# Turning six chunks of the next entry but one in slots 9 to 15, with the first pair's product a slot earlier

## The chip, the cores and the metric

The kernel runs on one core of a Trainium2 chip. The metric is the device time of one execution in microseconds (us), lower is better. The profile shows one further execution, with engines PE (TensorE), DVE (VectorE), ACT (ScalarE), POOL (GpSimd) and SP (SyncE, which here only issues transfers).

## What is computed

Eight entries of x, each 512 x 2048 in float32, have each an adapter number `id`. With xf the rows of an entry:

```
Bx   = xf @ B[id].T                      # 512 x 16
c    = Bx @ A[id].T                      # 512 x 2048, conditioning
r    = softmax(c @ gate_w.T)             # 512 x 8, routing
out  = ((c * (r @ in_scale)) @ sign(weight).T) * (r @ out_scale) + bias
x    = x + out
```

All of c has rank 16 and r has 8 columns, so the kernel works with p, the 128 products of a row's 16 Bx and 8 routing values, and with M, a 128 x 2048 matrix that is made from A[id], in_scale and sign(weight) once per adapter. Then the large product is p @ M.

## The kernel before

Entries are sorted by adapter on the chip, so that equal adapters follow each other. `isnew` says whether an entry's adapter differs from the one before it. With these inputs entries 0, 2, 4 and 6 need a new M and the others don't. After a long start (reading and turning the signs of the weight, M and p for entry 0), `body(k)` runs for the eight entries. Python unrolls it. Each engine has its own program; they meet in semaphores.

A body has 16 slots, s = 4 q + t: q is a quarter of 512 output columns and t a tile of 128 rows. For entry k a slot does: PE the matmul of the output scale into `ps_oscale` (L1104, one bank), ACT the evacuation of it into `scaled` (L655), PE the matmul p @ M into `ps_pre` (L1106, two instructions, three banks), DVE the multiplication of the two (L869) and the addition to x (L860). SP stores an output in halves of two row tiles per quarter (L304), and then, in the same queue, loads the same place with entry k+2 (`refill`, L308, L352 to L355).

In the same slots entry k+1 is prepared. Its 16 column chunks are turned by PE into `ps_x_T` (`transpose_x`, L885 to L894, four transposes each, two banks by turns) and evacuated by ACT into `x_T` (L533, 12 buffers). POOL adds the bias to rows whose chunks are all turned (L456). After eight chunks `product_x` (L896) multiplies them by the adapter's and the gate's weights (L901), in two groups per entry. Then come the fold (L909), the softmax on DVE, which is spread over slots 7 to 11 (`SOFT`), and `transpose_pr` in slot 14 (`PTR`), which ACT evacuates into `p_T` and `r_T`. In bodies where entry k+1 has a new adapter, 16 x 2 matmuls per quarter make its M (`product_m`, L915, in the slots with t = 1, 2, 3 at L1115, the last of them ahead of slot 15); POOL, ACT and DVE prepare its left side for entry k+2.

The tables `FIRST` (L232) and `SECOND` (L233) say which chunk is turned in a slot: those of FIRST ahead of the slot's matmuls (L1094), those of SECOND behind them (L1107). Numbers from 16 on mean chunks 0, 1, ... of entry k+2, in bodies with `ahead2` (0 to 5). Body 6 has only those under 16, body 7 none. ACT evacuates in the same places (L643 and L661). `GROUP` (L236) says in which slot, ahead of all else, a group's product stands. The waits that the text speaks of: a chunk whose number is a multiple of four waits for both halves of its quarter of x (L1084, L1087, then L888), every chunk waits until its bank of `ps_x_T` is free (L890), the scale's matmul waits for the evacuation of the slot before (L1103), and in slots with t = 1 PE waits for the evacuation of the slot's own scale ahead of `product_m` (L1113), whether a product follows or not.

SP's order in a body is: store (0,0), store (0,1), load (0,0), store (1,0), load (0,1), store (1,1), load (1,0), and so on, the load of a half behind the store that comes after its own; each load waits for the landing of the store of its half (L354).

Of the kernel before, what the change touches and what calls it, by code (L numbers as in the profile page):

```python
# [25 lines left out]
def adaln_ffn(nc, x, ids, lora_a, lora_b, weight, bias, gate_w, ics, ocs, out):  # L26
# [3 lines left out]
    C = H // P  # L30
# [3 lines left out]
    CQ = C // Q  # L34
# [21 lines left out]
    with ExitStack() as ctx:  # L56
# [172 lines left out]

        FIRST = {1: 5, 2: 7, 3: 9, 4: 11, 5: 13, 6: 15, 11: 16, 12: 17, 13: 18, 15: 19}  # L232
        SECOND = {0: 4, 1: 6, 2: 8, 3: 10, 4: 12, 5: 14}  # L233
        assert sorted([*FIRST.values(), *SECOND.values()]) == list(range(CQ, C + CQ))

        GROUP = {3: 0, 7: 1}  # L236
        FOLD = 7
        TAKE = FOLD + 1
        PTR = UN - 2
# [15 lines left out]
        def bank(k, s):  # L255
            return k.at(UN, s) % NPRE
# [3 lines left out]
        def dve_tiles(s):  # L260

            return sum(i % T not in POOL_TS for i in range(s + 1))
# [4 lines left out]
        def os_bank(ahead, s):  # L267

            return psM[:] if not ahead and s % 2 else psOs[:]

        def unit(table, s, ahead, ahead2):

            u = table.get(s)
            return None if u is None or not (ahead if u < C else ahead2) else u
# [247 lines left out]
        def _(act):  # L522
# [3 lines left out]
            def evac_x(e, u):  # L526

                n = C * e + u
                act.wait_ge(xtr_done, n + 1)
                if n >= XTB:  # L530

                    act.wait_ge(bx_done, (n - XTB) // GQ + 1)
                nc.scalar.activation(xT[:, n % XTB], psT[:, u % 2, :].rearrange("p (t n) -> p t n", t=T), ACT.Copy).then_inc(xT_ok, 1)  # L533
# [4 lines left out]
            def exps(count):  # L538
                act.wait_ge(exp_in, count)
                nc.scalar.activation(ex[:], ex[:], ACT.Exp).then_inc(exp_ok, 1)  # L540

            def evac_acc(count):

                act.wait_ge(bx_done, count)
                nc.scalar.activation(accs, psA, ACT.Copy).then_inc(acc_ok, 1)  # L545
# [23 lines left out]
            def evac_m0(q):  # L569
                act.wait_ge(m_done, q + 1)  # L570
                evac_m(0, q, psM2[q % 2]).then_inc(m_ok, 1)
# [59 lines left out]
            act.wait_ge(ostack_in, 16 * K2 // E)  # L631
            evac_pr(0, 1, psR0)
            evac_m0(Q - 1)
            for u in (2, 3):
                evac_x(1, u)

            def body(k, ahead, ahead2):
                new = news[k.k + 1] if ahead else None
                for s in range(UN):
                    q, t = divmod(s, T)  # L640
                    if ahead and s == FOLD:
                        evac_acc(k.at(G, 2 * G))
                    u = unit(FIRST, s, ahead, ahead2)  # L643
                    if u is not None:
# [14 lines left out]
                    if ahead and s == FOLD + 2:  # L659
                        exps(k.at(1, 2))  # L660
                    u = unit(SECOND, s, ahead, ahead2)  # L661
                    if u is not None:
# [219 lines left out]
        def _(pe):  # L882
            mm = nc.tensor.matmul

            def transpose_x(u, par, loaded, free):  # L885

                if loaded is not None:
                    pe.wait_ge(x_in[par][u // CQ], 2 * loaded)  # L888
                if free is not None:
                    pe.wait_ge(xT_ok, free)  # L890
                for t in range(T):
                    i = nc.tensor.transpose(psT[:, u % 2, t * P:(t + 1) * P], xb[:, par, t, u * P:(u + 1) * P],  # L892
                                            ident[:])
                i.then_inc(xtr_done, 1)  # L894

            def product_x(e, grp):  # L896

                pe.wait_ge(xT_ok, C * e + GQ * (grp + 1))
                for c in range(GQ * grp, GQ * (grp + 1)):
                    jj = c % CQ  # L900
                    i = mm(psA[jj * CT:(jj + 1) * CT, :], bcur[:, e % 2, c, :],  # L901
                           xT[:, (C * e + c) % XTB].rearrange("p t n -> p (t n)"), start=(c < CQ), stop=(c >= C - CQ))
                i.then_inc(bx_done, 1)
# [15 lines left out]
            def transpose_pr(ready, free, psR=psR):  # L919
                pe.wait_ge(rp_ok, ready)  # L920
                if free is not None:
                    pe.wait_ge(xT_ok, free)
                for t in range(T):
                    nc.tensor.transpose(psP[:, t, :], pn[:, t].rearrange("p r e -> p (r e)"), ident[:])  # L924
                for t in range(T):
                    i = nc.tensor.transpose(psR[0:K2, t, :], rparts[:, t].rearrange("p i j e -> p (i j e)"), identb[:])
                i.then_inc(pr_done, 1)
# [66 lines left out]

            def transpose_x1(*chunks):
                for u in chunks:
                    transpose_x(u, 1, 16 if u == 0 else None, C + u - 1)

            def first_m(*parts):

                for n in parts:
                    q, t = divmod(n, T)
                    if t == 0:
                        pe.wait_ge(wt_ok, T * (q + 1))
                        if q == 0:
                            pe.wait_ge(bt_ok, 2)
                    if q == 0:
                        pe.wait_ge(glow_ok, t + 1)
                    if t == 0 and q >= 2:
                        pe.wait_ge(m_ok, q - 1)  # L1010
                    i = product_m(q, range(t * CQ, (t + 1) * CQ), 0, psM2[q % 2])
                    if t == T - 1:
                        i.then_inc(m_done, 1)
# [41 lines left out]
            first_m(14)  # L1055
            transpose_pr(2, None, psR0)
            first_m(15)
            transpose_x1(2, 3)
            pe.wait_ge(m_ok, Q)
            pe.wait_ge(ostack_in, 16 * K2 // E)  # L1060

            def body(k, ahead, ahead2):
                def wait_pre(s):


                    u = s - NPRE
                    if ahead or u < 0:
                        pe.wait_ge(out_ok, k.at(UN, OSB + u + 1))
                    elif u % T in POOL_TS:
                        pe.wait_ge(mul_done, k.at(UN, OSB + u + 1))  # L1070
                    else:
                        pe.wait_ge(out_ok, k.at(UN, OSB + dve_tiles(u)))

                def slots(new):
                    for s in range(UN):
                        q, t = divmod(s, T)
                        sl = slice(q * QW, (q + 1) * QW)

                        def transpose(table):
                            u = unit(table, s, ahead, ahead2)  # L1080
                            if u is None:
                                return
                            if u < C:
                                loaded = k.half(16, 16 + 16 * k.par) if u % CQ == 0 else None  # L1084
                                transpose_x(u, 1 - k.par, loaded, k.at(C, C + u - 1))
                            else:
                                loaded = k.half(16, 32) if u == C else None  # L1087
                                transpose_x(u - C, k.par, loaded, k.at(C, C + u - 1))

                        if ahead and s in GROUP:  # L1090
                            if GROUP[s] == 0:
                                pe.wait_ge(bcur_ok, k.at(3, 6))
                            product_x(k.k + 1, GROUP[s])
                        transpose(FIRST)  # L1094
                        if ahead and s == PTR:
                            transpose_pr(k.at(2, 4), k.at(C, 2 * C + CQ - 1) if ahead2 else None)
                        if ahead and s == UN - 1:
                            with pe.If(new == 1):
                                product_m(q, M_CHUNKS[t], 1 - k.par)
                        if s == 0:  # L1100
                            pe.wait_ge(pT_ok, k.at(1, 1))
                            pe.wait_ge(rT_ok, k.at(1, 1))
                        pe.wait_ge(oscale_ok, k.at(UN, s + 1 if ahead or s < 2 else s))  # L1103
                        mm(os_bank(ahead, s), rT[:, k.par, t, :], oparts[:, sl], start=True, stop=True).then_inc(os_done, 1)  # L1104
                        wait_pre(s)
                        mm(psPre[:, bank(k, s)], pT[:, k.par, t, :], m[:, sl], start=True, stop=True).then_inc(pre_done, 1)  # L1106
                        transpose(SECOND)  # L1107
                        if ahead and t >= 1 and s < UN - 1:
                            if s == 1:
                                pe.wait_ge(glow_ok, k.at(Q, 2 * Q))  # L1110
                            if t == 1:

                                pe.wait_ge(oscale_ok, k.at(UN, s + 2))  # L1113
                            with pe.If(new == 1):
                                product_m(q, M_CHUNKS[t], 1 - k.par)  # L1115
                        if ahead and s == FOLD:
                            fold_tiles(k.at(1, 2), 1 - k.par)

                slots(news[k.k + 1] if ahead else None)
# [25 lines left out]
```

## Time and profile before

| | before |
| --- | --- |
| median of 3 runs | 403.9 us (403.79 to 404.02) |
| profiled execution | 403.67 us, its span 401.8 us |
| PE busy | 376.1 us, 94% of the span |
| POOL busy | 249.1 us, 62% |
| DVE busy | 212.1 us, 53% |
| ACT busy | 211.5 us, 53% |
| mean granted clock of PE | 0.989 |

The span goes from the first to the last instruction, the time of an execution is about 1.9 us more. Busy times of PE are those of matmuls that overlap each other, so an item's cost is best read as the distance between its start and the next one's. A line of the order of time has the start (us from the span's start), the duration of the merged run, engine, line, operation and tiles, the count, and in brackets the idle time before it with what released it. The engine's name with a q (SPq) is its queue of issued transfers.

### The profile page before, as it was taken

The numbers are of one execution on the slowest core, as the hardware profiler recorded it, in microseconds if no ns is written. First come the engines' busy times: TensorE is split into PE (matmuls) and PEld (weight loads), VectorE is DVE, ScalarE is ACT, GpSimd is POOL, SyncE is SP. The second block draws the span as 40 slices with busy tenths as digits, with TensorE's granted clock in tenths as the row PEclk, the third lists the DMA queues.
The fourth block names the chain that finished last, engine by engine and source line by source line (L and its number), as shares of the span: only waits on it lengthen the run. The fifth ranks groups of instructions, "written<-read, shape, count | busy, mean of one in ns | idle before, by whom it ended". The sixth has DMA issues, their size and how long they took to land.

```text
span 401.8 us, 6363 instructions
## 1 busy us (share of the span) xinstructions
PE 376.1 (94%) x1998; PEld 202.1 (50%) x1998; DVE 212.1 (53%) x407; ACT 211.5 (53%) x356; POOL 249.1 (62%) x240
## 2 busy tenths in 40 slices
PE   2868989999999999999999999999999999999894
PEld 2735554555555445555555445554555455554341
DVE  5543223256962355256952354356943354457995
ACT  1666886465753334465844234466835234565452
POOL 3351024999989533099999432199999341299263
PEclk9979999999999999999999999999999999999999
DMA  8999996917884555367986464377885364373465
GB/s 262 413 408 413 408 403 193 365 65 208 273 248 170 151 156 159 104 211 223 273 245 193 118 186 130 104 219 249 255 251 181 106 209 143 93 232 112 158 259 212
DMA packets 39919, 88.00 MB, mean 219 GB/s; under 512 B 3642, under 2 KB 4794, under 8 KB 37562
## 3 DMA queue, kind: packets, MB, share of 16 engines
q1 hardware_dynamic: 39850, 87.40, 66.0%
q8 instruction: 20, 0.33, 0.3%
q10 hardware_dynamic: 32, 0.13, 0.1%
q14 instruction: 17, 0.14, 0.1%
HBM read 53.67 MB, written 33.55 MB: 217 GB/s over the span
## 4 chain that ended last, share of the span: by engine, by line
PE 84%; ACT 7%; DMA 4%; issue 3%; DVE 1%; SPq 1%; ACTq 0%; DVEq 0%
PE ps_m L915 24%; PE ps_pre L1106 24%; PE ps_x_T L892 13%; PE ps_p_T L901 7%; PE ps_oscale L1104 6%; DMA x_rows<-in_L_ffn_weight_dram 4%; ACT scaled L559 3%; PE ps_pre L915 3%; ACT scaled L655 2%; PE ps_p_T L909 2%; PE ps_pre L934 1%; ACT x_T L533 1%; PE ps_oscale L934 1%; PE ps_p_T L924 1%; ACT r_T L552 1%
## 5 line engine op out<-in xcount | busy, mean ns | idle before, releaser
L456 POOL TENSOR_TENSOR x_rows<-x_rows,bias_rows 128x512 f32<-128x512 f32 x128 | 157.9, 1280 | 10.6 <-DMA bias_rows<-in_L_ffn_bias_dram 10.6
L869 DVE TENSOR_TENSOR ps_pre<-ps_pre,scaled 128x512 f32<-128x512 f32 x120 | 83.6, 697 | 133.1 <-ACT scaled L655 94.1
L1106 PE MATMUL ps_pre<-m_rows,p_T 128*128 128x512 f32 x256 | 130.9, 592 | 0.4 <-DVE x_rows L860 0.4
L533 ACT ACTIVATE x_T<-ps_x_T 128x512 f32<-128x512 f32 x128 | 73.5, 597 | 92.7 <-PE ps_x_T L892 92.2
L915 PE MATMUL ps_m<-sign_w_T,g_parts 128*128 128x512 fp8e4 x448 | 105.9, 384 | 1.5 <-DVE sign_w_T L726 0.8
L655 ACT ACTIVATE scaled<-ps_oscale 128x512 f32<-128x512 f32 x120 | 71.7, 597 | 36.5 <-PE ps_oscale L1104 36.4
L860 DVE TENSOR_TENSOR x_rows<-ps_pre,x_rows 128x512 f32<-128x512 f32 x120 | 82.8, 690 | 3.2
L892 PEld LDWEIGHTS ps_x_T<-ident,x_rows 128*128 128x128 f32 x512 | 60.3, 140 | 43.5 <-issue 34.3
L482 POOL TENSOR_TENSOR g_parts<-g_full,g_parts 128x512 f16<-128x512 f32 x24 | 27.9, 1161 | 82.9 <-ACT g_parts L524 82.9
L892 PE MATMUL ps_x_T<-ident,x_rows 128*128 128x128 f32 x512 | 73.1, 274 | 0.9 <-ACT x_T L533 0.3
L915 PEld LDWEIGHTS ps_m<-sign_w_T,g_parts 128*128 128x128 f16 x448 | 42.9, 99 | 59.7 <-issue 16.6
L429 POOL TENSOR_TENSOR g_full<-a_cols,in_scale_entry 128x512 f32<-128x512 f32 x32 | 42.1, 1326 | 31.3 <-DVE g_parts L731 27.8
L1106 PEld LDWEIGHTS ps_pre<-m_rows,p_T 128*128 128x128 f32 x256 | 48.9, 191 | 10.3 <-issue 2.0
L1104 PE MATMUL ps_oscale<-out_scale_stack,r_T 72*128 72x512 bf16 x120 | 45.8, 381 | 1.3 <-ACT scaled L655 0.6
L559 ACT ACTIVATE scaled<-x_rows 128x2048 fp8e4<-128x2048 f32 x16 | 30.4, 1916 | 5.1 <-DMA x_rows<-in_L_ffn_weight_dram 3.1
L901 PE MATMUL ps_p_T<-x_T,bx_logit_weights_now 128*32 128x512 f32 x256 | 30.8, 598 | 0.0
L1104 PEld LDWEIGHTS ps_oscale<-out_scale_stack,r_T 72*128 72x128 bf16 x120 | 12.2, 102 | 26.1 <-ACT scaled L655 12.7
L524 ACT ACTIVATE g_parts<-g_full 128x512 f16<-128x512 f32 x32 | 20.1, 628 | 0.0
L517 POOL TENSOR_TENSOR x_rows<-x_rows,scaled 128x512 f32<-128x512 f32 x8 | 10.1, 1267 | 13.1 <-DVE scaled L869 13.1
L726 DVE COPY sign_w_T<-ps_oscale 128x1024 f16<-128x1024 f16 x8 | 5.5, 690 | 20.7 <-PE ps_oscale L934 20.7
L915 PE MATMUL ps_pre<-sign_w_T,g_parts 128*128 128x512 fp8e4 x64 | 15.0, 379 | 0.8 <-DVE sign_w_T L726 0.8
L545 ACT ACTIVATE p_rows<-ps_p_T 128x512 f32<-128x512 f32 x8 | 4.8, 600 | 19.6 <-PE ps_p_T L901 19.6
(114 smaller groups left out, 184.6 us busy)
## 6 DMA issues: line engine op xcount, KB each, us to landing
x_rows<-in_x_dram SPq DMA_DIRECT2D x64, 512.0 KB, 5.2
out_dram<-x_rows SPq DMA_DIRECT2D x62, 512.0 KB, 3.6
x_rows<-in_L_ffn_weight_dram SPq DMA_DIRECT2D x16, 1024.0 KB, 11.6
a_cols<-in_L_cond_A_dram SPq DMA_DIRECT2D x1, 1024.0 KB, 6.4
m_rows<-in_L_cond_B_dram SPq DMA_DIRECT2D x1, 1024.0 KB, 10.2
bias_rows<-in_L_ffn_bias_dram SPq DMA_DIRECT2D x1, 1024.0 KB, 9.6
out_dram<-x_rows SPq DMA_DIRECT2D x4, 256.0 KB, 2.6
out_scale_stack<-p_T SPq DMA_DIRECT2D x9, 32.0 KB
```

The lines of the kernel that those rows point to most:

```text
L429: nc.gpsimd.tensor_tensor(gtmp[:, grp % 2].rearrange("p c (r e) -> p c r e", e=E), cols.unsqueeze(3).broadcast_to([P, CQ, R, E]), icsb[:]. ...
L456: nc.gpsimd.tensor_tensor(xs, xs, biasb[:, q * QW:(q + 1) * QW], ALU.add).then_inc(xbias_ok, 1)
L533: nc.scalar.activation(xT[:, n % XTB], psT[:, u % 2, :].rearrange("p (t n) -> p t n", t=T), ACT.Copy).then_inc(xT_ok, 1)
L559: nc.scalar.activation(sgn[:, w % 2, :], xb[:, 1, w % 4, :], ACT.Sign, saturate=False).then_inc(sign_ok, 1)
L655: nc.scalar.activation(scaled[:, s % OSB, :], os_bank(ahead, s), ACT.Copy).then_inc(oscale_ok, 1)
L860: V.tensor_tensor(xs, psPre[:, bank(k, s)], xs, ALU.add).then_inc(out_ok, 1)
L869: V.tensor_tensor(to, pre, by, ALU.mult).then_inc(mul_done, 1)
L892: i = nc.tensor.transpose(psT[:, u % 2, t * P:(t + 1) * P], xb[:, par, t, u * P:(u + 1) * P], ident[:])
L901: i = mm(psA[jj * CT:(jj + 1) * CT, :], bcur[:, e % 2, c, :], xT[:, (C * e + c) % XTB].rearrange("p t n -> p (t n)"), start=(c < CQ), stop ...
L915: i = mm(to, g[:, par, part, c, :], wt8[:, c // 2, c % 2, q * QW:(q + 1) * QW], start=(c == 0 and part == 0), stop=(c == C - 1 and part == 1))
L1104: mm(os_bank(ahead, s), rT[:, k.par, t, :], oparts[:, sl], start=True, stop=True).then_inc(os_done, 1)
L1106: mm(psPre[:, bank(k, s)], pT[:, k.par, t, :], m[:, sl], start=True, stop=True).then_inc(pre_done, 1)
```

## The change

The number of chunks that are turned before body 0 starts, or of entry k+2 in body k, becomes a name, `LEAD`, and is 6 where it was 4. FIRST and SECOND hold chunks 6 to 21 instead of 4 to 19. Chunk 7 is turned in slot 1, 8 behind slot 1's matmuls, 9 in slot 2, 10 behind slot 2's matmuls, 11 in slot 3. Nothing is turned behind the matmuls of slot 3, nor ahead of those of slot 4. Slots 9 to 13 and 15 turn chunks 16 to 21, which belong to entry k+2, where slots 11, 12, 13 and 15 turned 16 to 19. The first group's product stands in slot 2 instead of 3. At the start chunks 4 and 5 of entry 1 are turned too.

```diff
-        FIRST = {1: 5, 2: 7, 3: 9, 4: 11, 5: 13, 6: 15, 11: 16, 12: 17, 13: 18, 15: 19}
-        SECOND = {0: 4, 1: 6, 2: 8, 3: 10, 4: 12, 5: 14}
-        assert sorted([*FIRST.values(), *SECOND.values()]) == list(range(CQ, C + CQ))
-
-        GROUP = {3: 0, 7: 1}
+
+        LEAD = 6
+        FIRST = {1: 7, 2: 9, 3: 11, 5: 13, 6: 15, 9: 16, 10: 17, 11: 18, 12: 19, 13: 20, 15: 21}
+        SECOND = {0: 6, 1: 8, 2: 10, 4: 12, 5: 14}
+        assert sorted([*FIRST.values(), *SECOND.values()]) == list(range(LEAD, C + LEAD))
+
+        GROUP = {2: 0, 7: 1}
...
-            for u in (2, 3):
+            for u in range(2, LEAD):
                 evac_x(1, u)
...
-                    transpose_x(u, 1, 16 if u == 0 else None, C + u - 1)
+                    transpose_x(u, 1, 16 if u % CQ == 0 else None, C + u - 1)
...
-            transpose_x1(2, 3)
+            transpose_x1(2, 3, 4, 5)
...
-                                loaded = k.half(16, 32) if u == C else None
+                                loaded = k.half(16, 32) if u % CQ == 0 else None
...
-                            transpose_pr(k.at(2, 4), k.at(C, 2 * C + CQ - 1) if ahead2 else None)
+                            transpose_pr(k.at(2, 4), k.at(C, 2 * C + LEAD - 1) if ahead2 else None)
```

## Rows read from the trace of the kernel before

**Rows 1.** Stretches: body 1 and body 2; length, then busy us of each engine.

```profile
111.50:169.50 58.00, 57.76 (x289) 29.42 (x289) 24.24 (x45) 23.05 (x44) 30.50 (x28) 1.00 0.55 168
169.50:201.00 31.50, 30.75 (x162) 16.95 (x162) 23.36 (x44) 21.95 (x42) 30.45 (x28) 1.00 0.76 226
```

**Rows 2.** PE in order of time, short body 2, slots 1 to 14.

```profile
171.47 0.38 PE L1104 MATMUL ps_oscale<-out_scale_stack,r_T 72*128 72x512 bf16 x1
...
173.72 0.38 PE L1104 MATMUL ps_oscale<-out_scale_stack,r_T 72*128 72x512 bf16 x1
...
181.58 0.38 PE L1104 MATMUL ps_oscale<-out_scale_stack,r_T 72*128 72x512 bf16 x1
...
188.63 0.38 PE L1104 MATMUL ps_oscale<-out_scale_stack,r_T 72*128 72x512 bf16 x1
...
189.71 0.38 PE L1104 MATMUL ps_oscale<-out_scale_stack,r_T 72*128 72x512 bf16 x1
...
191.03 0.39 PE L1104 MATMUL ps_oscale<-out_scale_stack,r_T 72*128 72x512 bf16 x1
...
195.15 0.60 PE L892 MATMUL ps_x_T<-ident,x_rows 128*128 128x128 f32 x4
195.58 0.38 PE L1104 MATMUL ps_oscale<-out_scale_stack,r_T 72*128 72x512 bf16 x1
...
197.28 0.63 PE L924 MATMUL ps_p_T<-ident,p_rows 128*128 128x128 f32 x4 [0.46 <-ACT scaled L655]
```

**Rows 3.** ACT in order of time, short body 2, the scales of slots 1, 13.

```profile
172.21 0.61 ACT L655 ACTIVATE scaled<-ps_oscale 128x512 f32<-128x512 f32 x1
...
196.27 0.59 ACT L655 ACTIVATE scaled<-ps_oscale 128x512 f32<-128x512 f32 x1
```

**Rows 4.** SP's queue in order of time, body 2: second halves of quarters 0, 1, 2.

```profile
185.16 0.40 SPq L308 DMA_DIRECT2D x_rows<-in_x_dram  x1
...
193.39 0.39 SPq L308 DMA_DIRECT2D x_rows<-in_x_dram  x1
...
201.16 0.72 SPq L308 DMA_DIRECT2D x_rows<-in_x_dram  x1
```

**Rows 5.** Issue to landing (last number) of those three; then L308 from 80 us.

```profile
x_rows<-in_x_dram SPq DMA_DIRECT2D x1, 512.0 KB, 5.7
...
x_rows<-in_x_dram SPq DMA_DIRECT2D x1, 512.0 KB, 4.7
...
x_rows<-in_x_dram SPq DMA_DIRECT2D x1, 512.0 KB, 6.4
...
DMA to landing us min/median/max: 3.7/5.0/6.5
```

**Rows 6.** PE in order of time: long body 1, slots 9, 13; body 3, start.

```profile
145.18 0.38 PE L1104 MATMUL ps_oscale<-out_scale_stack,r_T 72*128 72x512 bf16 x1
...
146.35 2.33 PE L915 MATMUL ps_m<-sign_w_T,g_parts 128*128 128x512 fp8e4 x10
...
157.37 0.60 PE L892 MATMUL ps_x_T<-ident,x_rows 128*128 128x128 f32 x4
...
159.28 2.33 PE L915 MATMUL ps_m<-sign_w_T,g_parts 128*128 128x512 fp8e4 x10 [0.24 <-ACT scaled L655]
...
200.95 0.38 PE L1104 MATMUL ps_oscale<-out_scale_stack,r_T 72*128 72x512 bf16 x1
...
208.19 0.60 PE L892 MATMUL ps_x_T<-ident,x_rows 128*128 128x128 f32 x4
```

**Rows 7.** Order of time at the end of the start: PE, ACT.

```profile
78.86 1.04 PE L892 MATMUL ps_x_T<-ident,x_rows 128*128 128x128 f32 x8
...
79.65 1.07 ACT L533 ACTIVATE x_T<-ps_x_T 128x512 f32<-128x512 f32 x2
```

**Rows 8.** PE early in the start; then a stretch: length, PE busy, clock.

```profile
24.79 1.08 PE L934 MATMUL ps_oscale<-ident,scaled 128*128 128x128 f16 x8 [2.00 <-ACT scaled L559]
...
26.00:28.00 2.00, 1.35 (x4) 0.50 1.08 412
```

## The prediction

> **What bounds the kernel now.** I read the page first: TensorE (PE) is busy 94% of the span. Then the table of stretches, one for each of the eight entries. An entry whose adapter equals the one before ("old": entries 1, 3, 5 and 7, prepared in bodies 0, 2, 4 and 6) gives a body of about 31.5 us with PE busy 30.75 us; one with a new adapter (bodies 1, 3 and 5) a body of 58.0 us with PE busy 57.76 us [rows 1]. A body is named here by whether it makes the next entry's product with the signed weight ("long") or not ("short"). PE is the bound in both, so the order of moved work matters only where PE stands still before or after. The third view is PE's order of time in short body 2, from 169.53 to 200.95 us, to be read for start to start distances: an item costs what passes until the next one starts. There a slot without other work takes 1.08 us (0.22 for the output scale's matmul, 0.86 for the two behind it) and a chunk's four transposes take 0.43 us [rows 2]. What goes beyond these is waiting.
>
> Slots 1, 5, 9 and 13 carry such a wait. After the slot's matmuls PE stands at `pe.wait_ge(oscale_ok, ...)` (L1113) until ScalarE (ACT) has evacuated this slot's scale, even where no product follows. Slot 1 to slot 2 takes 2.25 us for 1.08 + 2 x 0.43 of work, so 0.3 is waiting; slot 9 to slot 10 takes 1.32, so 0.24; slot 13, which has a chunk ahead of its scale, takes 2.13 from its first transpose to the next item for 1.51 of work, so 0.62 [rows 2]. ACT's rows say why: a chunk ahead makes ACT evacuate it before the scale, and in slot 13 that scale is done at 196.86 (196.27 + 0.59), 0.42 before PE goes on [rows 3].
>
> **The change, part by part.** Total work stays: the same 128 chunks, products and matmuls. In each body with two more behind it, slots 3 and 4 lose one chunk each and slots 9 and 10 gain one each; chunks 16 to 18 are turned two slots earlier than now, 19 three, and two more, 20 and 21, come in slots 13 and 15. The last short body (6) only loses two, and the start gains them.
>
> *The start.* Four chunks instead of two are turned ahead of body 0. PE issues chunks 2 and 3 from 78.86 to 79.73, ACT evacuates them back to back from 79.65 for 1.07 us, thus to 80.72 [rows 7]. There are two banks, so chunk 4 waits for the first (about 80.3) and chunk 5 for the second (80.78). What hid that before was slot 0's matmuls, now queued behind. Body 0 reaches slot 1 about 1.40 later for 0.87 more work: +0.5 (bounds 0 and 1.1).
>
> *The first pair's product in slot 2.* Its last chunk, 7, is now turned in slot 1 and is evacuated before slot 1's scale, for which PE waits anyway. Its length doesn't change. Cost 0 (bounds -0.1 and +0.1); if the wait at the end of slot 1 were gone, it would be the evacuation of chunk 7, at most 0.6.
>
> *Slot 3 without a second chunk.* In short bodies slot 4's scale matmul now follows slot 3's matmuls directly. It needs slot 3's scale out of its single bank. With two chunks ahead ACT starts the scale 0.74 after its matmul (171.47 to 172.21) and takes 0.61 [rows 2, 3]; PE would be ready after 1.08 and goes at about 1.39: +0.3 in bodies 0, 2, 4 and 6. In long bodies the product of slot 3 covers it. 4 x 0.3 = +1.2 (bounds 0 and 1.6). VectorE (DVE) has two banks of slack there and isn't late.
>
> *Slot 9 with a chunk ahead of its scale.* It becomes like slot 13: the wait grows from 0.24 to 0.62, +0.4 in each of three short bodies. In long bodies slot 9 takes 1.17 for 1.08 now, and slot 13 1.91 for 1.51 [rows 6]: +0.3 each. Queued behind this wait are chunk 17 and slot 10's matmuls. Together 3 x 0.4 + 3 x 0.3 = +2.1 (bounds 0 and 2.5).
>
> *The loads.* Chunks 16 to 21 belong to the entry after next, whose rows come into the buffer that the present entry's output leaves. Chunk 16 needs both halves of quarter 0, chunk 20 both of quarter 1, chunk 8 (turned in slot 1 now, formerly slot 2) both of quarter 2. The queue on SyncE (SP) issues half 1 of a quarter only behind the store of half 0 of the next quarter, thus after the output of slots 5, 9 and 13. In body 2 these issues stand at 185.16, 193.39 and 201.16 [rows 4] and their data land 5.7, 4.7 and 6.4 us later [rows 5], at 190.86, 198.09 and 207.56.
>
> First wait, chunk 16. Slot 9 would be reached at 189.14: 189.71 less two chunks (0.87), plus 0.3 of slot 4. The load moves with slot 5's scale matmul, 3.58 behind it (181.58 to 185.16) [rows 2, 4], which comes at 181.01: issue 184.59. Wait = landing time L - 4.55. With 5.7: 1.15; I take 1.1 for the three short bodies.
>
> Second wait, chunk 20. From the start of chunk 16 slot 13 is due after 2.13 + 3 x 1.51 = 6.68. The load is issued 0.43 + 3.58 = 4.0 after that same start. Wait = L - 2.7, and as no load after the start landed in under 3.7 us [rows 5], it is at least 1.0. I take L = 4.9, near the 4.7 of this very load: 2.2.
>
> Third wait, chunk 8 in the long body behind. The load of quarter 2's half 1 goes out 4.0 after the start of chunk 20. Chunk 8's place, slot 1's second, is 1.08 + 2 x 0.43 + 1.08 = 3.0 after the body's start (now it is at 208.19, 0.63 after the landing), and the body starts 2.13 + 3.67 = 5.8 after chunk 20's start (197.28 to 200.95 is 3.67) [rows 2, 6]. Wait = L - 4.8. With 6.4 it is 1.6, with the median of 5.0 it is 0.2. I take 1.1, nearer to the row of the load itself: 3 x. The stores around it will be a little further apart than now.
>
> In long bodies the first two waits don't arise: slot 13 comes 12.2 us after slot 9 there [rows 6], and slots 5 to 9 hold as much of the product. POOL's bias additions wait for transposes that come no later; it isn't late. The stores issued by SP move with the outputs and keep their order.
>
> Nothing gives time back: PE has no slack behind a wait. Sum: 0.5 + 1.2 + 2.1 + 3 x (1.1 + 2.2 + 1.1) = 17.0 us. The profiled execution took 403.67 us (span 401.8 and 1.9 around it); with 17.0 it is 420.7. The median is 403.9, 0.2 above it: 420.9.
>
> For what a load of 512 KB takes, the Trainium skill (DMA: Bandwidth & Descriptors, "Anatomy of one DMA") has a fixed part of about 2 us plus bytes by 436 GB/s for a transfer issued from GpSimd, which makes an estimate of 3.2 us here; the trace has 3.7 at best. By the page the waits would be 0, 0.5 and 0, and the sum 5.3 us.
>
> **The rivals.** (a) Loads land sooner. With the shortest row, 3.7 us, for all [rows 5], the waits are 0, 1.0 and 0: 3.8 + 3.0 = 6.8, 410.7 us. For it speaks that PE's waits thin the traffic; against it, that in the short bodies these very loads took 4.7 to 6.4. With the waits between that and mine the time is 411 to 416.5. (b) No wait for a load at all, because the loads are ahead of what I read: 0.5 + 1.2 + 2.1 = 3.8, 407.7 us. Only the second formula's being wrong by over 2 us allows that. (c) The clock falls. In the start PE stood idle 2.00 us ahead of the weight's transposes at 24.79, and from 26 to 28 us the granted clock was 0.50, the lower level [rows 8], with PE little occupied before. If the 2.2 us wait of slot 13 did that for some 6 to 7 us of work, it costs up to 3.4 in each short body: 420.9 + 10.2 = 431. Against it: PE is otherwise full in the bodies. The Trainium skill (TensorE: Matmul & The Clock Gate, Part 1) says that idling throttles the array to half rate; by that, (c) is the case to fear. (d) Faster: the waits of slots 9 and 13 end with DVE's softmax work, not with ACT, and two more chunks in slots 9 and 10 fill them. Then 0.24 + 0.62 in three short and 0.1 + 0.4 in three long bodies go, less 0.5 at the start: 403.9 - 3.6 = 400.3. It decides only if, besides, the loads land before slots 9 and 13. Against it stand ACT's end at 196.86 and PE's start 0.42 behind [rows 2, 3].
>
> **How the numbers follow.** My forecast 62% (its own range 416.5 to 425); (a) 18%; (b) 6%; (c) 9%; (d) 4%, and 1% for a balance within 0.2% (about what a measurement of this kernel can tell from no change). The range has my case and the nearer part of (a): 412 to 425. Faster 4%, same 1%, slower 95%.
>
> **What would show it.** Right: in the profile after, PE's weight loads of the transposes wait for the DMA of x about 13 us in total, in three places of every pair of bodies; short bodies grow by about 4.0 us, long ones by 1.4, body 6 stays 0.87 less 0.3 shorter; PE's busy time is unchanged. Wrong: no such waits (b), a granted clock under 1.00 in the bodies (c), or slots 13 that no longer wait (d).

## The result and the profile after

The changed kernel takes 423.7 us (median of four runs, 422.15 to 424.04) where the one before takes 403.9: the ratio is 1.049, 95% interval 1.046 to 1.051. The forecast was 420.9 with a range of 412 to 425. Its profiled execution took 422.15 us, with a span of 420.3 us, 18.5 more than before. Runs over 1.5% above the fastest of their kernel are left out of comparisons; this concerns two runs of one experiment below.

From the profile's page of the changed kernel, the lines of the engines and of PE's clock, and its row of the transposes (L894 was L892):

```profile
PE 380.0 (90%) x1998; PEld 203.6 (48%) x1998; DVE 212.7 (51%) x407; ACT 210.8 (50%) x356; POOL 249.4 (59%) x240
...
PEclk9989999999999999998999999999899999999999
...
L894 PE MATMUL ps_x_T<-ident,x_rows 128*128 128x128 f32 x512 | 74.0, 277 | 14.2 <-DMA x_rows<-in_x_dram 12.5
```

PE has as many instructions as before, and its busy time is up by 3.9 us (376.1 before). Ahead of the transposes PE stood idle for 0.9 us before and stands idle for 14.2 now, 12.5 of it for the loads of x. The clock has two new dips in the slices.

Stretches of the changed kernel, cut at the bodies; length, then busy us of PE, weight loads, DVE, ACT and POOL, then granted clock and DMA:

```profile
80.20:115.60 35.40, 31.17 (x162) 16.80 (x159) 22.07 (x42) 21.41 (x42) 29.60 (x28) 1.00 0.59 176
115.60:175.30 59.70, 57.95 (x289) 29.52 (x289) 24.34 (x45) 23.07 (x44) 30.53 (x28) 1.00 0.53 152
175.30:212.30 37.00, 32.43 (x161) 17.64 (x161) 23.39 (x44) 21.59 (x42) 30.54 (x28) 0.95 0.72 213
...
271.30:308.90 37.60, 32.67 (x161) 17.80 (x161) 23.48 (x44) 21.57 (x42) 30.48 (x28) 0.95 0.70 210
```

Short body 2 is 37.0 us long (31.5 before), long body 1 59.7 (58.0) [rows 1]. In two short bodies the granted clock is 0.95. Where the time went shows in PE's order of time of the changed kernel (in brackets the idle time ahead and what released it):

```profile
77.76 1.04 PE L894 MATMUL ps_x_T<-ident,x_rows 128*128 128x128 f32 x8
...
82.13 0.38 PE L1106 MATMUL ps_oscale<-out_scale_stack,r_T 72*128 72x512 bf16 x1
...
101.45 0.66 PE L894 MATMUL ps_x_T<-ident,x_rows 128*128 128x128 f32 x4 [1.35 <-DMA x_rows<-in_x_dram]
...
103.53 0.66 PE L894 MATMUL ps_x_T<-ident,x_rows 128*128 128x128 f32 x4 [0.34 <-ACT scaled L657]
...
109.66 0.66 PE L894 MATMUL ps_x_T<-ident,x_rows 128*128 128x128 f32 x4 [1.36 <-DMA x_rows<-in_x_dram]
...
120.14 0.66 PE L894 MATMUL ps_x_T<-ident,x_rows 128*128 128x128 f32 x4 [1.31 <-DMA x_rows<-in_x_dram]
...
149.83 0.60 PE L894 MATMUL ps_x_T<-ident,x_rows 128*128 128x128 f32 x4
...
151.70 2.33 PE L917 MATMUL ps_m<-sign_w_T,g_parts 128*128 128x512 fp8e4 x10 [0.20 <-ACT scaled L657]
...
183.55 0.38 PE L1106 MATMUL ps_oscale<-out_scale_stack,r_T 72*128 72x512 bf16 x1
...
184.94 0.39 PE L1106 MATMUL ps_oscale<-out_scale_stack,r_T 72*128 72x512 bf16 x1 [0.15 <-ACT scaled L657]
...
196.95 1.12 PE L894 MATMUL ps_x_T<-ident,x_rows 128*128 128x128 f32 x4 [1.76 <-DMA x_rows<-in_x_dram]
...
199.97 0.60 PE L894 MATMUL ps_x_T<-ident,x_rows 128*128 128x128 f32 x4
...
206.44 0.66 PE L894 MATMUL ps_x_T<-ident,x_rows 128*128 128x128 f32 x4 [1.76 <-DMA x_rows<-in_x_dram]
...
216.13 0.66 PE L894 MATMUL ps_x_T<-ident,x_rows 128*128 128x128 f32 x4 [0.63 <-DMA x_rows<-in_x_dram]
...
292.58 0.66 PE L894 MATMUL ps_x_T<-ident,x_rows 128*128 128x128 f32 x4 [1.52 <-DMA x_rows<-in_x_dram]
...
302.02 0.86 PE L894 MATMUL ps_x_T<-ident,x_rows 128*128 128x128 f32 x4 [2.59 <-DMA x_rows<-in_x_dram]
...
304.80 1.06 PE L926 MATMUL ps_p_T<-ident,p_rows 128*128 128x128 f32 x4
...
312.30 0.66 PE L894 MATMUL ps_x_T<-ident,x_rows 128*128 128x128 f32 x4 [0.20 <-DMA x_rows<-in_x_dram]
```

The nine waits for a load stand where they were looked for: chunk 16 in slot 9 (101.45, 196.95, 292.58), chunk 20 in slot 13 (109.66, 206.44, 302.02) and chunk 8 in slot 1 of the long body behind (120.14, 216.13, 312.30). They take 4.6, 5.7 and 2.1 us of idle time, 12.5 in all. The scale's matmul of slot 4 comes 1.39 after that of slot 3 (183.55 to 184.94), with 0.31 of waiting, as worked out. A slot 9 that began with chunk 16 takes 2.08 (101.45 to 103.53) where slot 13 took 2.13 [rows 2], in the long body 1.87 (149.83 to 151.70) where slot 13 took 1.91 [rows 6]. The start, from its last pair's transposes to slot 1, takes 4.37 us (77.76 to 82.13), where it took 2.91 (78.86 [rows 7] to slot 1 of body 0, at 81.77), 1.46 more: 0.87 of work and 0.6 of waiting.

Only 0.4 of these 1.46 us shows in this execution: body 0 begins at 80.18 us, where it began at 79.81. The same work ahead of the last pair's transposes was done 1.1 us sooner (77.76 against 78.86). The granted clock from 20 to 30 us (length, PE busy, clock, DMA), first of the kernel before, then of the changed one, was higher in the changed one, and so it was from 30 to 40 us, with 1.00 against 0.92:

```profile
20.00:30.00 10.00, 6.83 (x36) 0.74 1.03 407
...
20.00:30.00 10.00, 6.86 (x47) 0.83 1.03 409
```

This is luck of the execution and not of the change: in the other traces of the kernels that turn six chunks ahead body 0 begins at 80.1 to 81.5 us, in those that turn four ahead at 78.6 to 80.7. With a start as long as in the execution before, this one would have taken about 423.3 us (an estimate, 422.15 + 1.1), near the median of 423.7.

SyncE's queue in the changed kernel, the loads of the second halves of quarters 0, 1 and 2 in body 2 [rows 4]:

```profile
190.48 0.40 SPq L310 DMA_DIRECT2D x_rows<-in_x_dram  x1
...
202.31 0.40 SPq L310 DMA_DIRECT2D x_rows<-in_x_dram  x1
...
210.47 0.40 SPq L310 DMA_DIRECT2D x_rows<-in_x_dram  x1
```

and from issue to landing of each (last number) [rows 5]:

```profile
x_rows<-in_x_dram SPq DMA_DIRECT2D x1, 512.0 KB, 6.4
...
x_rows<-in_x_dram SPq DMA_DIRECT2D x1, 512.0 KB, 4.1
...
x_rows<-in_x_dram SPq DMA_DIRECT2D x1, 512.0 KB, 5.6
```

They land at 196.9, 206.4 and 216.1, and the transposes start at 196.95, 206.44 and 216.13.

What wasn't in the sum is PE's clock. Stretches of 2 us in body 2 of the changed kernel; length, PE busy, granted clock, DMA:

```profile
194.00:196.00 2.00, 1.19 (x5) 1.00 0.57 180
196.00:198.00 2.00, 1.05 (x5) 0.63 1.01 304
198.00:200.00 2.00, 2.00 (x5) 0.52 0.78 197
200.00:202.00 2.00, 2.00 (x13) 1.00 0.06 22
```

During the wait of slot 9, between 196 and 197, the clock went to its lower level, 1.2 GHz (granted clock 0.5), and stayed there until 200: from chunk 16 to chunk 17 it is 3.02 us (196.95 to 199.97), where body 0 at the full clock needs 2.08, thus 0.9 for the clock. In body 4 it fell just behind the wait of slot 13, while chunk 20 was turned (0.86 us in place of 0.66). From chunk 20 to `transpose_pr` it is 2.78 there (302.02 to 304.80), 0.6 more than the 2.20 of body 2, and about 0.45 is lost behind. Together some 1.9 us of this execution.

### The profile page after: what moved, and what is told of

It reads as the page before. It is cut to its first block, busy times and chain, and to the rows that moved or that the text cites. A ratio compares the mean times of both kernels' runs of the same rounds, so it can differ in the third digit from the quotient of the medians.

```text
span 420.3 us, 6363 instructions
## 1 busy us (share of the span) xinstructions
PE 380.0 (90%) x1998; PEld 203.6 (48%) x1998; DVE 212.7 (51%) x407; ACT 210.8 (50%) x356; POOL 249.4 (59%) x240
## 4 chain that ended last, share of the span: by engine, by line
PE 64%; DMA 15%; ACT 8%; issue 5%; DVE 4%; SPq 2%; ACTq 0%; DVEq 0%
PE ps_m L917 23%; PE ps_pre L1108 15%; DMA x_rows<-in_x_dram 12%; PE ps_x_T L894 10%; PE ps_p_T L903 6%; PE ps_oscale L1106 4%; ACT scaled L657 3%; DMA x_rows<-in_L_ffn_weight_dram 3%; ACT scaled L561 3%; PE ps_pre L917 3%; DVE ps_pre L871 2%; DVE x_rows L862 2%; ACT x_T L535 1%; PE ps_pre L936 1%; PE ps_p_T L911 1%
## 5 line engine op out<-in xcount | busy, mean ns | idle before, releaser
L1108 PE MATMUL ps_pre<-m_rows,p_T 128*128 128x512 f32 x256 | 132.6, 599 | 0.4 <-DVE x_rows L862 0.4
L894 PEld LDWEIGHTS ps_x_T<-ident,x_rows 128*128 128x128 f32 x512 | 60.0, 141 | 61.0 <-issue 30.9
L894 PE MATMUL ps_x_T<-ident,x_rows 128*128 128x128 f32 x512 | 74.0, 277 | 14.2 <-DMA x_rows<-in_x_dram 12.5
L519 POOL TENSOR_TENSOR x_rows<-x_rows,scaled 128x512 f32<-128x512 f32 x8 | 10.2, 1270 | 12.5 <-DVE scaled L871 12.5
L903 PEld LDWEIGHTS ps_p_T<-x_T,bx_logit_weights_now 128*32 128x32 f32 x256 | 7.0, 109 | 17.5 <-issue 14.5
```

## The experiments

The theory: a quarter of the entry after next can be turned only when the output of its last slot has been stored, its place loaded again, and both have landed. Six chunks ask for quarters 0, 1 and 2 ahead of that. Beside the loads only the scale's wait in slots with t = 1, the bare slot 4 and the start cost some 3.8 us. The rivals: the order on PE and ACT costs the most; or these waits end with other engines' work; or the queue's order makes the loads late. All times are medians; the kernel before, run beside them on the same chip, took 403.5 to 403.7.

**The loads and stores cut to an eighth,** in the changed kernel and in the one before. Both leave out most of the output and of the later inputs; the engines' instructions all stay:

```diff
+            def part(q, h):
+                return slice(halves[h].start, halves[h].start + 1), slice(q * QW, q * QW + P)
...
-                        store_half(here, k.par, q, h, halves[h])
+                        store_part(here, k.par, q, h)
...
-                load_half(after, k.par, q, h)
+                load_part(after, k.par, q, h)
```

> The changed kernel, with every store inside bodies 0 to 6 and every load of the entry after next cut to one row tile and 128 columns (64 KB instead of 512 KB), so that output and later inputs are partly left out; all instructions on the engines stay. Theory (PE waits for loads, about 13.9 us by its profile, and a clock that falls after these waits, about 2 us): both go, 423.7 - 16 = 407.7 us, and the profile shows no wait of the transposes for a DMA. Rival (the order of chunks on PE and ACT costs the most, the loads only end last): 415 us or more. Rival (the order is better and the loads hide it): below 403.9 us.

> The kernel before with the same cut of stores and loads, so its output is partly left out. Theory: no wait for a load before, 403.9 us, within 0.5. If loads or DMA traffic cost something in the kernel before too, it is faster by that.

Measured: 407.1 us (ratio to before 1.009, 1.006 to 1.012) and 403.2 us (0.999, 0.997 to 1.001). Median from issue to landing of the cut loads in the changed kernel:

```profile
x_rows<-in_x_dram SPq DMA_DIRECT2D x48, 64.0 KB, 2.1
```

At 2.1 us a load is ahead of all three places. The changed kernel loses 16.6 of its 423.7 us: the 12.5 us of idle time for loads, up to 0.2 at each restart (chunk 16 in body 0 comes 1.51 late with 1.35 of idle time), and the clock, whose new dips are gone. In the kernel before transfers cost nothing that can be measured. What is left, 3.9 between the two cut kernels, is the 3.8 worked out for rival (b). It stands where it was looked for: between the traces of the two, short bodies 0, 2 and 4 differ by 0.6, 0.7 and 0.8 us (0.7 forecast), long ones by 0.25 (0.3 forecast), and body 0 begins 1.5 later (1.4 forecast). PE's order of time in the cut version shows the same waits for ACT, in slot 4 and after slot 9 of body 2:

```profile
181.43 0.39 PE L1117 MATMUL ps_oscale<-out_scale_stack,r_T 72*128 72x512 bf16 x1 [0.15 <-ACT scaled L668]
...
193.55 0.66 PE L905 MATMUL ps_x_T<-ident,x_rows 128*128 128x128 f32 x4 [0.35 <-ACT scaled L668]
```

**One chunk alone moved,** in the kernel before:

```diff
-        FIRST = {1: 5, 2: 7, 3: 9, 4: 11, 5: 13, 6: 15, 11: 16, 12: 17, 13: 18, 15: 19}
+        FIRST = {1: 5, 2: 7, 3: 9, 4: 11, 5: 13, 6: 15, 9: 16, 12: 17, 13: 18, 15: 19}
```

> The kernel before with chunk 16 alone moved from slot 11 to slot 9. Theory: the first load wait (1.15 to 1.7 us in three short bodies) and the longer wait for the slot's own scale (0.35 in six bodies): 403.9 + 3.5 to 5.1 + 2.1 = 409.5 to 411 us. Rival (the load would be in time if slots 3 and 4 hadn't been made shorter): only the scale's wait, 406.0 us.

Measured: 409.5 us, ratio 1.015 (1.011 to 1.018), as the theory had it. PE's order of time of this kernel has three waits for loads, all ahead of slot 9:

```profile
101.79 0.96 PE L892 MATMUL ps_x_T<-ident,x_rows 128*128 128x128 f32 x4 [1.61 <-DMA x_rows<-in_x_dram]
...
194.61 0.66 PE L892 MATMUL ps_x_T<-ident,x_rows 128*128 128x128 f32 x4 [1.08 <-DMA x_rows<-in_x_dram]
...
285.64 0.66 PE L892 MATMUL ps_x_T<-ident,x_rows 128*128 128x128 f32 x4 [0.77 <-DMA x_rows<-in_x_dram]
```

So the first load is behind slot 9 even with slots 3 and 4 as full as before. This one move costs 5.9 us against the 403.6 of the kernel before on the same chip. The idle times sum to 3.5 us, the wait for the scale of slot 9 adds what was worked out (the long bodies, without a wait for a load, are 0.3 to 0.6 longer), and in this execution the clock fell once more, in body 0: the granted clock is 0.50 from 102 to 104 us, behind 1.61 us of idle time.

**Chunks 20 and 21 late,** in the changed kernel:

```diff
-        FIRST = {1: 7, 2: 9, 3: 11, 5: 13, 6: 15, 9: 16, 10: 17, 11: 18, 12: 19, 13: 20, 15: 21}
-        SECOND = {0: 6, 1: 8, 2: 10, 4: 12, 5: 14}
+        FIRST = {1: 7, 2: 9, 3: 11, 5: 13, 6: 15, 9: 16, 10: 17, 11: 18, 12: 19, 15: 20}
+        SECOND = {0: 6, 1: 8, 2: 10, 4: 12, 5: 14, 15: 21}
...
+                        if ahead2 and s == UN - 1:
+                            pe.wait_ge(rT_ok, k.at(1, 2))
...
-                            transpose_pr(k.at(2, 4), k.at(C, 2 * C + LEAD - 1) if ahead2 else None)
+                            transpose_pr(k.at(2, 4), k.at(C, 2 * C + CQ - 1) if ahead2 else None)
```

> The changed kernel with chunk 20 in slot 15 ahead of its matmuls and 21 behind them, none in slot 13. Theory: the second load wait goes (2.1 us in three bodies), slot 13's scale wait shrinks (0.35 in six bodies), so does the clock's part (1 to 2 us): 423.7 - 6.2 - 2.1 - 1.5 = 414 us (412.5 to 415.5), the first and third waits stay. Rival (the second wait only moves to the next consumer): 420 us or more.

Measured: 423.6 and 425.75 us in the two runs that are compared (two more took 430.0 and 430.7), not faster than the changed kernel's 423.7. My expectation failed and the rival held. In PE's order of time the second wait is gone, but the third, ahead of chunk 8 in the long bodies, has grown (it was 0.2 to 1.3 in the changed kernel):

```profile
121.47 0.66 PE L894 MATMUL ps_x_T<-ident,x_rows 128*128 128x128 f32 x4 [3.35 <-DMA x_rows<-in_x_dram]
...
216.72 0.66 PE L894 MATMUL ps_x_T<-ident,x_rows 128*128 128x128 f32 x4 [2.86 <-DMA x_rows<-in_x_dram]
...
313.77 0.77 PE L894 MATMUL ps_x_T<-ident,x_rows 128*128 128x128 f32 x4 [3.46 <-DMA x_rows<-in_x_dram]
```

Its idle time for loads sums to 13.9 us, 1.4 more than the 12.5. The expectation had taken the third wait to stay as it was, as if quarter 2's load moved with PE's slot 13. SyncE's queue in body 2, the store of quarter 2's second half and the load of that half:

```profile
206.43 0.37 SPq L306 DMA_DIRECT2D out_dram<-x_rows  x1
...
210.42 0.40 SPq L310 DMA_DIRECT2D x_rows<-in_x_dram  x1
```

The store that follows slot 13's output left earlier (209.09, where it was 209.91), but the load had to wait for the landing of its own half's store, which follows the output of slot 11 and left no earlier than in the changed kernel (206.43 for 206.11). So the load left at 210.42 for 210.47, while body 3 began 1.6 us earlier (210.67 for 212.31), and the load landed after 6.3 us in place of 5.6. The wait that was taken away had hidden most of the next: the three third waits grew from 2.1 to 9.7 us together.

**All chunks that open a quarter late,** six still ahead:

```diff
-        FIRST = {1: 7, 2: 9, 3: 11, 5: 13, 6: 15, 9: 16, 10: 17, 11: 18, 12: 19, 13: 20, 15: 21}
-        SECOND = {0: 6, 1: 8, 2: 10, 4: 12, 5: 14}
+        FIRST = {1: 7, 3: 9, 4: 11, 5: 13, 6: 15, 10: 16, 11: 17, 12: 18, 13: 19, 15: 20}
+        SECOND = {0: 6, 2: 8, 3: 10, 4: 12, 5: 14, 15: 21}
```

(with the same two changes of waits as in the kernel before this one)

> Six chunks of the next entry but one as in the change, the first pair's product in slot 2, but every chunk that opens a quarter is turned where its load has landed: 16 in slot 10, 20 and 21 in slot 15, 8 behind slot 2's matmuls as in the kernel before. Theory: what costs is the landing of a quarter at its first chunk; now only the start (0.6), the longer scale wait in slot 1 (0.35 in seven bodies) and slot 13's in the rest, and a short wait for chunk 16 (0.3 to 0.9 in three bodies) are left: 403.9 + 5 = 409 us (407.5 to 410.5). Rival (with six chunks ahead the loads are behind as a whole, wherever they are asked for): 420 us or more.

Measured: 408.2 us, ratio 1.011 (1.009 to 1.013). From its list of waits:

```profile
PE ps_p_T L903 <- ACT scaled L657: 2.7, 4, 0.7
...
PE ps_x_T L894 <- DMA x_rows<-in_x_dram: 0.2, 1, 0.2
```

Of 12.5 us for loads 0.2 is left, and slot 1's longer wait for its scale has come: 2.7 us ahead of the product in the four short bodies. So most of the cost isn't the number of chunks ahead, but where a quarter's first chunk stands. Still, six chunks ahead bring nothing here: this kernel is 4.5 us slower than the one before.

**The product back in slot 3,** in the changed kernel: `GROUP = {3: 0, 7: 1}`.

> The changed kernel with the first group's product back in slot 3. Theory: the product's slot costs nothing either way, 423.7 us, within 1.5. Rival (the product in slot 2 brings the wait for the loads or the scale nearer): 1.5 us or more apart.

Measured: 424.3 us (423.2 to 426.3) against 423.7 (422.2 to 424.0). The product's slot costs nothing that these runs can tell, as expected.

**The scale's wait moved into the branch,** in the kernel before:

```diff
-                            if t == 1:
-
-                                pe.wait_ge(oscale_ok, k.at(UN, s + 2))
                             with pe.If(new == 1):
+                                if t == 1:
+                                    pe.wait_ge(oscale_ok, k.at(UN, s + 2))
                                 product_m(q, M_CHUNKS[t], 1 - k.par)
```

> The kernel before with the wait for the slot's own scale in slots 1, 5, 9 and 13 moved into the branch that makes the product, so that it is only done where a product follows. Theory (this wait costs 0.3, 0.2, 0.24 and 0.62 in short bodies): 1.2 less in three short bodies and 0.5 in body 6, some of it given back to loads or to the softmax, 400 us (399 to 401.5). Rival (these waits end with VectorE's or a load's work): 403.6 us, unchanged.

Measured: 399.3 us, ratio 0.989 (0.987 to 0.992), as the theory had it and faster than both kernels. From PE's order of time in short body 2, slot 13's last matmuls of the kernel before, then the same matmuls of this kernel and what follows them:

```profile
195.80 1.02 PE L1106 MATMUL ps_pre<-m_rows,p_T 128*128 128x512 f32 x2
...
193.21 1.02 PE L1106 MATMUL ps_pre<-m_rows,p_T 128*128 128x512 f32 x2
194.14 0.66 PE L924 MATMUL ps_p_T<-ident,p_rows 128*128 128x128 f32 x4
```

0.93 from one to the other, where 0.86 is the work and 1.48 was spent before (195.80 to 197.28 [rows 2]). The earlier slots bring back two short waits for loads, 0.8 us together, ahead of chunk 8. Besides this edit, chunks 16, 17 and 18 a slot earlier, in slots 10, 11 and 12:

> The same, and chunks 16, 17 and 18 a slot earlier, in 10, 11 and 12, so that slot 13 has no chunk ahead of its scale. Theory: long bodies save 0.3 more each, the short ones wait some tenths for chunk 16's load: within 1 us of the kernel with the moved wait alone, 399 to 401. Rival (chunk 16's load lands later than slot 10 asks): 1 us or more slower than that kernel.

Measured: 400.3 us, ratio 0.991 (0.990 to 0.993), thus 1.0 us slower than the moved wait alone, just where the theory's range ends and the rival's begins. Its order of time has the rival's waits, 0.73, 0.27 and 0.22 us ahead of chunk 16 in bodies 0, 2 and 4. In the traces of the kernels that turn chunk 16 in slot 11 there is no such wait.

**The load ahead of the next store,** in SyncE's order, in the changed kernel and in the kernel with the moved wait:

```diff
                     for h in range(2):
+                        if ahead2 and q and h == 0:
+                            refill(k, after, q - 1, 1)
                         sp.wait_ge(out_ok, k.at(UN, OSB + T * q + halves[h].stop))
                         store_half(here, k.par, q, h, halves[h])
 
-                        if ahead2 and (q, h) != (0, 0):
-                            refill(k, after, *((q, 0) if h else (q - 1, 1)))
+                        if ahead2 and h:
+                            refill(k, after, q, 0)
```

> The changed kernel with SyncE's order changed: the load of a quarter's second half is issued ahead of the wait for the next quarter's first output, as soon as its own half's store has landed. Theory (a quarter becomes usable an output, a store's landing and a load's landing after its last slot): the wait of slot 13 goes, as that load now leaves about 3.5 us earlier; the one for quarter 2 grows by most of it, since its store still follows the output of slot 11; net 421 us (418.5 to 422.5). Rival (the queue's order alone makes the loads late): the second and third waits both go, 416 us or less.

> The kernel before with the scale's wait moved into the branch (399.3 us) and the same new order of loads on SyncE. Theory: its loads of quarters 1 and 3 leave earlier, but the waits that are left are for quarter 2, whose load is bound by its store's landing: 399.3 us, within 0.7. If the queue's order held quarter 2 back, 1 us faster.

Measured: 415.7 us (ratio 1.030, 1.026 to 1.033), and 400.3 us (0.992, 0.990 to 0.995) for the other. Both are misses. The first is as fast as the rival said (416), but not for the rival's reason, which was that the second and third waits both go. The waits of slot 13, in bodies 2 and 4 (1.49 in body 0):

```profile
201.83 0.66 PE L896 MATMUL ps_x_T<-ident,x_rows 128*128 128x128 f32 x4 [1.39 <-DMA x_rows<-in_x_dram]
...
295.62 0.65 PE L896 MATMUL ps_x_T<-ident,x_rows 128*128 128x128 f32 x4 [2.55 <-DMA x_rows<-in_x_dram]
```

These, of which my theory said that they go, stayed: 5.4 us together, where they were 5.7. The first waits fell from 4.6 to 1.1 and the third ones from 2.1 to 0.3; in body 2 both are gone. Over the whole, idle time for loads is 6.9 us instead of 12.5. Quarter 0's load (188.63) now stands ahead of the next store (189.21):

```profile
188.63 0.40 SPq L310 DMA_DIRECT2D x_rows<-in_x_dram  x1
189.21 0.40 SPq L306 DMA_DIRECT2D out_dram<-x_rows  x1
```

It hardly leaves earlier (15.0 us after the start of body 2, where it was 15.2), but it lands 4.9 us after its issue where it took 6.4; in bodies 0 and 4 it is 5.4 for 6.1 and 5.4 for 6.2. Quarter 1's second half leaves earlier (2.6 us after chunk 16's start in body 2, where it was 5.4), but takes longer: 5.6, 5.6 and 6.3 us in the three bodies where it took 4.1, 4.1 and 5.0. So the wait of slot 13 stays. Quarter 2's load leaves 3.1 us after chunk 20's start (204.9 after 201.83) instead of 4.0 (210.47 after 206.44), because it needn't wait for the output of slot 13, and takes about as long as before (5.8 for 5.6). I had taken it as bound by its own store's landing alone. So the first wait shrank by the landing, the third by the issue.

The other kernel was expected at 399.3 within 0.7, and its median is 1.0 above. In the traces its seven bodies take together 295.4 us, and 295.6 without the new order. So the queue's order did nothing there, and the difference of the medians isn't explained by the bodies.

## Why the prediction was right, and what it missed

*What bounds, and where the loads wait.* Right: PE bounds, and there are nine waits in the three named places. All load waits together, restarts and clock included, cost 16.6 us by the cut transfers, and 13.2 were forecast, with nothing for the clock.

*First wait.* Mis-sized: 1.1 was taken, idle time was 1.35, 1.76 and 1.52. The formula, landing less 4.55, with body 2's 6.4 us gives 1.85. The load landed after 6.1, 6.4 and 6.2 us in the three bodies, where the 5.7 of one row was taken. Why it is slower than before isn't shown.

*Second wait.* 2.2 taken, 1.36, 1.76 and 2.59 measured. In body 0, at the full clock, the load left 4.0 us after chunk 16's start, as worked out, and landed after 4.1, not 4.9. In body 2, where the lower clock stretched slot 9, it left 5.4 after it. *Third.* 1.1 taken, 1.31, 0.63 and 0.20 measured. The means of the two, 1.9 and 0.7, are under what was taken, that of the first, 1.5, above: the errors partly cancel. What the forecast didn't say is how the three hang together, so that the second hides most of the third; the kernel with late chunks showed it.

*Slot 4, slot 9, the start.* 1.2, 2.1 and 0.5 forecast, 3.8 together. The kernels with cut transfers differ by 3.9 us, and each row agrees: 0.31 in slot 4, 2.08 for slot 9 of a short body, 1.87 in a long one, 0.6 at the start. *The product in slot 2:* 0 forecast, nothing measured.

*The clock.* This step failed: the sum had no term for it, and it was a rival of 9% at 431 us, worked out as three falls of up to 3.4 us each. It fell in two of three short bodies of the profiled execution, for 1.9 us together. There it fell at idle times of 1.76 and 2.59 us, and at another of 1.76 us it didn't. The Trainium skill (TensorE: Matmul & The Clock Gate, Part 1) has idleness throttle the array to half rate; the trace agrees in the level, a granted clock of 0.5. PE's busy time, which was to be unchanged, rose by 3.9 us: by 0.5 in body 0 and, where the clock fell, by 1.7 and 2.0 in bodies 2 and 4.

*The total.* That the sum's 420.7 for this execution is only 1.4 us under its 422.15 is partly luck, as its start was 1.1 us shorter for another reason. From the last pair of the start on, the changed kernel is 19.6 us longer than the one before, 2.6 more than the 17.0 forecast. The clock took 1.9 of the 19.6, and the terms beside the loads 3.6, by the spans of the two kernels with cut transfers. That leaves about 14.1 for the load waits (12.5 idle, the rest at the restarts) where 13.2 were forecast. Against the medians the forecast is 2.8 us low, and the range of 412 to 425 holds the 423.7. The other three runs were 1.2 to 1.9 us slower than the profiled one. They have no trace; a start without that luck would explain 1.1 of it.

*Body by body.* Short bodies grew by 3.7, 5.6 and 6.2 us (4.0 forecast), long ones by 1.7, 1.0 and 0.6 (1.4), and body 6 is 0.6 shorter as forecast.

Loads of 512 KB took 4.1 to 6.4 us in body 2, and 64 KB took 2.1. The Trainium skill (DMA: Bandwidth & Descriptors, "Anatomy of one DMA") has a fixed part of about 2 us plus bytes by bandwidth, for a transfer issued from GpSimd; that makes an estimate of 3.2 us for 512 KB, which the loads here exceed, and of 2.15 us for 64 KB, with which the trace agrees. The sum with it, 5.3 us, was far too small.

## What to carry to other kernels

When work on the next data is moved forward, follow every chunk back to its load, and the load to the store that frees its place, and to the output that the store waits for: the sum of these landings says the earliest slot, and a wait that is taken away at one place comes back at the next if the chain behind it isn't shorter. Where a queue makes a load wait for an output that it doesn't need, issue the load first: that took 8 us off the changed kernel, and nothing off one that hardly waits for loads. A wait that only guards a conditional piece of work belongs inside the condition: that alone brought 1.1% here.

## What was not expected of the hardware

How long a 512 KB load takes to land isn't told by its order with a store alone. In bodies 0, 2 and 4 quarter 0's load (its second half) took 6.1, 6.4 and 6.2 us when it left 0.55 us behind a store, and 5.4, 4.9 and 5.4 us when it left ahead of it. But quarter 1's took 4.1, 4.1 and 5.0 us in the same distance behind a store, and 5.6, 5.6 and 6.3 when it left ahead of one. What makes the difference isn't shown.

PE's clock went to 1.2 GHz at idle times as short as 1.5 us in stretches where PE was otherwise full, and not at each such time. In the kernel with chunks 20 and 21 late it fell at 1.49 us of idle time, as chunk 16's transposes in body 4 and the stretch from them on (length, PE busy, clock, DMA) show; just before, it was 1.00:

```profile
293.59 1.06 PE L894 MATMUL ps_x_T<-ident,x_rows 128*128 128x128 f32 x4 [1.49 <-DMA x_rows<-in_x_dram]
...
293.50:295.00 1.50, 1.41 (x6) 0.57 1.00 254
```

In the same trace it fell at 3.46 us too, but not at 3.35 and 2.86. With the transfers cut, and no such idle times, it stayed at 2.4 GHz through bodies 0 to 6.

A wait ahead of a conditional branch costs more than the work that it waits for. In slot 4 of the changed kernel, with no branch behind the wait, PE goes on 0.06 us after ACT's end (184.28 + 0.60 in the line below, then 184.94). In slot 13 of the kernel before, with a branch that isn't taken behind the wait, it is 0.42 (196.86 to 197.28 [rows 2, 3]).

```profile
184.28 0.60 ACT L657 ACTIVATE scaled<-ps_oscale 128x512 f32<-128x512 f32 x1
```

In slot 1 of that kernel the scale was even done at 172.82 [rows 3], before PE was through with its own work ahead of the wait (172.98), and 0.3 us passed all the same. The branch alone doesn't cost this: slots 10 and 11 of body 2 have it without a wait and take 1.09 and 1.08 from their scale's matmul to the next chunk, which is their work alone, and with the wait moved inside 0.07 is left in slot 13. Which part of the wait takes the time isn't shown.
